# State-space stage of a fused model kernel: unrolled token-major chunk units in place of channel-major sequence turns

**Profiler page.** One profiled execution on the slowest core, in us unless ns is written; L12 is line 12 of the kernel. 1 busy time (PEld: TensorE's weight loads), 2 busy tenths in 40 slices (PEclk: granted clock), 3 DMA queues, 4 the chain that ended last, 5 costly groups with the idle time before them and its releaser, 6 DMA issues. The chain is left out here.

```text
span 1942.5 us, 31340 instructions
## 1 busy us (share of the span) xinstructions
PE 1453.4 (75%) x9931; PEld 908.2 (47%) x9931; DVE 1225.1 (63%) x3171; ACT 986.3 (51%) x2106; POOL 719.6 (37%) x738
## 2 busy tenths in 40 slices
PE   3378787288999999999999985348888888750785
PEld 1144444155666666666665554114334433340674
DVE  5788884777777777777777773455555555351564
ACT  4655553466766776666777763343223332150442
POOL 1377775433333333333333330222221122145365
PEclk9666867599999999999999997667878777655897
DMA  1000000111111111111111010430000000002320
GB/s 50 1 1 1 1 1 24 69 26 27 25 26 26 26 26 23 24 26 26 26 26 25 21 23 12 142 94 6 6 1 5 5 0 0 0 1 79 88 59 15
DMA packets 45000, 51.76 MB, mean 27 GB/s; under 512 B 21025, under 2 KB 32163, under 8 KB 44722
## 3 DMA queue, kind: packets, MB, share of 16 engines
q1 hardware_dynamic: 42066, 43.53, 8.6%
q0 software_dynamic: 2784, 6.35, 1.0%
HBM read 17.15 MB, written 11.97 MB: 15 GB/s over the span
## 5 line engine op out<-in xcount | busy, mean ns | idle before, releaser
L938 ACT ACTIVATE a_prob<-a_psS,a_nmax,a_rc 128x128 f32<-128x128 f32 x512 | 192.2, 456 | 123.4 <-DVE a_nmax L1095 121.1
L1023 POOL TENSOR_TENSOR a_qr<-a_cq,a_sq_rot 128x512 f32<-128x512 f32 x64 | 81.5, 1273 | 336.2 <-DVE a_sq_rot L1070 336.2
L773 PE MATMUL a_psA<-s_wqkv,a_hT 128*128 128x512 f32 x384 | 187.9, 627 | 18.0 <-issue 16.6
L1093 DVE TENSOR_REDUCE a_mraw<-a_psS 128x4 f32<-128x512 f32 x128 | 87.8, 686 | 101.3 <-PE a_psS L791 99.6
L1471 POOL TENSOR_TENSOR s_Cdec<-s_dec,s_xc 64x512 f32<-64x512 f32 x32 | 42.4, 1324 | 220.6 <-ACT s_dec L1439 220.6
L427 POOL TENSOR_TENSOR s_root<-s_ss,con_sb 128x4 f32<-128x4 f32 x104 | 104.7, 1007 | 31.4 <-DVE s_ss L384 27.7
L773 PEld LDWEIGHTS a_psA<-s_wqkv,a_hT 128*128 128x128 f32 x384 | 70.5, 197 | 95.9 <-issue 94.1
L520 PE MATMUL s_psY<-s_hC,con_sb 128*128 128x320 f32 x208 | 112.7, 648 | 0.0
L1026 POOL TENSOR_TENSOR a_ck<-a_ck,a_sk_rot 128x512 f32<-128x512 f32 x64 | 81.7, 1276 | 75.5 <-DVE a_sk_rot L1070 75.5
L836 PE MATMUL a_psA<-a_v_skew,a_probT 128*64 128x65 f32 x1024 | 85.2, 226 | 30.6 <-issue 25.5
L867 PE MATMUL a_psT<-a_fnT,s_up 128*128 128x512 f32 x192 | 97.9, 634 | 12.3 <-issue 8.3
(11 more groups left out here) (277 smaller groups left out, 3971.8 us busy)
## 6 DMA issues: line engine op xcount, KB each, us to landing
a_v_skew<-a_v SPq DMA_DIRECT2D x112, 130.0 KB, 2.4
by_expert<-s_pad SPq DMA_DIRECT2D x1, 5050.5 KB, 29.1
e_blk<-by_expert SPq DMA_DIRECT2D x39, 129.5 KB, 2.2
s_wts<-ew SPq DMA_DIRECT2D x8, 515.0 KB, 7.7
a_ft<-y_tok SPq DMA_DIRECT2D x16, 128.0 KB
s_xin<-xn_tok SPq DMA_DIRECT2D x8, 256.0 KB, 2.3
a_ft<-y_tok SPq DMA_DIRECT2D x16, 127.0 KB
s_wqkv<-wqkv SPq DMA_DIRECT2D x1, 1536.0 KB, 8.3
```

The source lines that it names most:

```text
L773: pe.matmul(psA[:, i, :], h, w["wqkv"][:, layer(n), i, :], start=True, stop=True).then_inc(sem, 1)
L938: last = act.activation(prob[:, r, p, :], psS[:, r, p * P:(p + 1) * P], ACT.Exp, bias=nmax[:, r, p:p + 1], scale=rc[:, k % 4, h:h + 1])
L1093: step(dve, dve.tensor_reduce(mraw[:, r, :], psS[:, r, :].rearrange("p (h c) -> p h c", h=PAIRS), AX.X, ALU.max, negate=True), S.mraw, 2 * ...
```

**Timings so far.**

| quantity | value |
|---|---|
| median of the timed runs | 1949.55 us (1949.24 to 1954.4) |
| the profiled execution | 1944.3 us, its span 1942.5 us |
| PE busy, whole span | 1453.4 us (75%) |
| DVE busy, whole span | 1225.1 us (63%) |
| ACT busy, whole span | 986.3 us (51%) |
| POOL busy, whole span | 719.6 us (37%) |
| granted TensorE clock, mean | 0.838 |

**Computes.**

```python
x, Bm, Cm = split(silu(causal_conv4(xBC) + conv_b), [256, 320])   # z, xBC, dt = split(X @ W_in.T)
xh = x.reshape(b, l, NHEADS=4, HEADDIM=64);  dt = softplus(dt + dt_bias)
dA = jnp.exp(dt * -jnp.exp(A_log))
dBx = jnp.einsum('blh,bln,blhp->blhpn', dt, Bm, xh)

def step(h, inp):
    dA_t, dBx_t, C_t = inp
    h = h * dA_t[:, :, None, None] + dBx_t
    y = jnp.einsum('bhpn,bn->bhp', h, C_t)
    return (h, y)

_, ys = jax.lax.scan(step, h0, ...)
y = (ys + D[None, None, :, None] * xh).reshape(b, l, D_INNER)
y = y * jax.nn.silu(z)
y = y * jax.lax.rsqrt(jnp.mean(y * y, axis=-1, keepdims=True) + EPS) * norm_w
return y @ W_out.T
```

**Change tried.** Stage 2 is rewritten; everything else stays. The hardware loop becomes 38 unrolled steps (FRONT = 5 ahead of the first unit). In step k TensorE opens unit k + 1, does the body of unit k, and finishes unit k - 1. Double buffers hold R, E, M, Xdt, Xs and Btok. The output lies token-major: M is the stationary operand and Xdt the moving one, the skip term D * x is a matmul with a diagonal matrix, and the carried state enters as one matmul of C with the state of all heads, 256 columns wide, multiplied by a [128, 4] decay afterwards on VectorE. Those decays, and the ones for Xs and the state, come once for a sequence from three matmuls with 16 columns each and one Exp of [128, 48]; the [64, 512] sums in psC, their Exp and the GpSimd product Cdec are gone. B and C are projected and convolved together in 128 partitions (3 groups in place of 4), and the convolution reads PSUM with no copy to SBUF; C is then moved to partitions 0 to 63 by a DMA. Gating moves to GpSimd, the mean square to a Square with accumulation on ScalarE, and the inverse root to Ln and Exp. Each unit has two transposes of its gated output, a copy, and its own output projection. The lines below are the new ones; what they replace is in the listing above.

```diff
+        diagD = sb("diagD", [P, 2, P])
...
+        Cs = sb("Cs", [SSTATE, 2, SEQ])
...
+        UNITS2, FRONT = BATCH * TILES, 5
+        steps = range(-FRONT, UNITS2 + 1)
...
+            def front(b, f):
+                if f == 0:
+                    pe.wait_ge(S.xT, b + 1)
+                    at_least(pe, S.silu, silus(b - 1, SIL_Z01))
                     for j in range(TILES):
+                        last = pe.matmul(psA[:, 1, j * SHEADS:(j + 1) * SHEADS], xT[:, tok(j)], win[:, WC - SHEADS:WC],
+                                         start=True, stop=True, skip_group_check=True)
                     last.then_inc(S.dtp, 1)
+                    pe.matmul(psA[:, 0, :], win[:, 2 * INNER:2 * INNER + P], xT[:, :], start=True, stop=True).then_inc(S.pBC, 1)
+                if f == 1:
+                    pe.wait_ge(S.a, b + 1)
+                    pe.wait_ge(S.u, b + 1)
+                    for i, sums in enumerate((tri, strict, con["ones"])):
+                        last = pe.matmul(psA[:, 1, i * 16:(i + 1) * 16], sums[:, 0:P], a[:, b, :, :], start=True, stop=True,
+                                         skip_group_check=True)
+                    last.then_inc(S.cum, 1)
+                    pe.wait_ge(S.conv, 3 * b + 1)
+                    pe.matmul(psA[:, 0, :], win[:, INNER + P:2 * INNER], xT[:, :], start=True, stop=True).then_inc(S.px1, 1)
+                if f == 2:
+                    pe.wait_ge(S.dec, b + 1)
+                    pe.matmul(psA[:, 1, :], win[:, INNER:INNER + P], xT[:, :], start=True, stop=True).then_inc(S.px0, 1)
+                    pe.wait_ge(S.conv, 3 * b + 2)
+                    project_z(b, 0, 2, S.pz23)
+                if f == 3:
+                    pe.wait_ge(S.conv, 3 * b + 3)
+                    project_z(b, 1, 0, S.pz01)
+            def project_z(b, bank, first, sem):
+                for i in range(2):
+                    last = pe.matmul(psA[:, bank, i * INNER:(i + 1) * INNER], xT[:, tok(first + i)], win[:, 0:INNER],
+                                     start=True, stop=True, skip_group_check=True)
+                last.then_inc(sem, 1)
+            def open_unit(k):
+                b, c = divmod(k, TILES)
+                q, t = b % 2, tok(c)
+                pe.wait_ge(S.R, k + 1)
+                at_least(pe, S.E, k)
+                pe.matmul(psE[:, :], strict[:, :], R[:, k % 2, :, :], start=True, stop=True).then_inc(S.seg, 1)
+                pe.wait_ge(S.silu, silus(b, SIL_X0))
+                at_least(pe, S.Xdt, k)
+                at_least(pe, S.Btok, k)
+                for h in range(2):
+                    pe.transpose(psX[:, h * P:(h + 1) * P], xc[:, q, X0 + h, t], con["ident"])
+                pe.transpose(psX[:, 2 * P:2 * P + SSTATE], xc[0:SSTATE, q, BC, t], con["ident"][0:64, 0:64]).then_inc(S.xtok, 1)
+                pe.wait_ge(S.C, 16 * (b + 1))
+                at_least(pe, S.Gm, k)
+                pe.matmul(psG[:, 0:P], xc[0:SSTATE, q, BC, t], Cs[:, q, t], start=True, stop=True,
+                          skip_group_check=True).then_inc(S.G, 1)
+            def body(k):
+                b, c = divmod(k, TILES)
+                q, t = b % 2, tok(c)
+                if c < TILES - 1:
+                    pe.wait_ge(S.Xs, k + 1)
+                    pe.wait_ge(S.Btok, k + 1)
+                    at_least(pe, S.state, states(k - 1))
+                    pe.matmul(psS[0:SSTATE, 0:INNER], Btok[:, k % 2, :], Xs[:, k % 2, :, :], start=True, stop=True,
+                              skip_group_check=True).then_inc(S.St, 1)
+                at_least(pe, S.y, k)
+                if c:
+                    pe.wait_ge(S.state, states(k - 1))
+                    pe.matmul(psY[:, INNER:2 * INNER], Cs[:, q, t], state[:, (c - 1) % 2, :, :], start=True, stop=True,
+                              skip_group_check=True)
+                pe.wait_ge(S.Xdt, k + 1)
+                pe.wait_ge(S.M, k + 1)
+                for r in range(2):
+                    pe.matmul(psY[:, r * P:(r + 1) * P], xc[:, q, X0 + r, t], diagD[:, r, :], start=True, stop=False,
+                              skip_group_check=True)
+                    for h in (2 * r, 2 * r + 1):
+                        last = pe.matmul(psY[:, h * HD:(h + 1) * HD], M[:, k % 2, h, :], Xdt[:, k % 2, h, :], start=False,
+                                         stop=True, skip_group_check=True)
+                last.then_inc(S.Y, 1)
+            def transpose_gated(k):
+                pe.wait_ge(S.yg, k + 1)
+                at_least(pe, S.ytok, k)
+                for h in range(2):
+                    last = pe.transpose(psT[:, h * P:(h + 1) * P], yg[:, k % 2, h * P:(h + 1) * P], con["ident"])
+                last.then_inc(S.yt, 1)
+            def project_out(k):
+                pe.wait_ge(S.yT, k + 1)
+                for h in range(2):
+                    last = pe.matmul(psT[:, 2 * P:3 * P], ygT[:, h, :], wout[:, h, :], start=h == 0, stop=h == 1, skip_group_check=True)
                 last.then_inc(S.out, 1)
+            for k in steps:
+                s, f = divmod(k + FRONT, TILES)
+                if is_unit(k + 1):
+                    open_unit(k + 1)
+                if f == 0 and is_seq(s):
+                    transpose_input(s)
+                if is_unit(k - 1):
+                    transpose_gated(k - 1)
+                if is_unit(k):
+                    body(k)
+                if is_seq(s):
+                    front(s, f)
+                if is_unit(k - 1):
+                    project_out(k - 1)
...
+            def inverse_root(k):
+                act.wait_ge(S.yg, k + 1)
+                step(act, act.activation(junk[:, :], yg[:, k % 2, :], ACT.Square, accum_out=ssq[:, k:k + 1]), S.sq, k + 1)
+                step(act, act.activation(lrs[:, k:k + 1], ssq[:, k:k + 1], ACT.Ln, bias=eps[:, :], scale=1.0 / INNER), S.rl, k + 1)
+                act.activation(rs[:, k:k + 1], lrs[:, k:k + 1], ACT.Exp, scale=-0.5).then_inc(S.rs, 1)
...
+            def decays(b):
+                act.wait_ge(S.cum, b + 1)
+                act.activation(decs[:, b, :, :, :].rearrange("p i j h -> p (i j h)"), psA[:, 1, 0:48], ACT.Exp).then_inc(S.dec, 1)
...
+            for k in steps:
+                s, f = divmod(k + FRONT, TILES)
+                if is_unit(k + 1):
+                    decay(k + 1)
+                if f == 0 and is_seq(s):
+                    copy_input(s)
+                if is_unit(k - 1):
+                    copy_gated(k - 1)
+                if is_unit(k + 1):
+                    copy_B(k + 1)
+                if is_unit(k - 1):
+                    inverse_root(k - 1)
+                if f == 0 and is_seq(s):
+                    softplus(s)
+                if f == 1 and is_seq(s):
+                    decays(s)
+                if f == 3 and is_seq(s):
+                    gates(s)
         @block.gpsimd
         def _(pool):
...
+            def decayed_state(k):
+                b, c = divmod(k, TILES)
+                pool.wait_ge(S.state, states(k - 1))
+                pool.tensor_tensor(sm[:, :, :], state[:, (c - 1) % 2, :, :], spread(decs[0:SSTATE, b, 2, c, :], 2, HD),
+                                   ALU.mult).then_inc(S.smul, 1)
+            def gate(k):
+                b, c = divmod(k, TILES)
+                pool.wait_ge(S.y, k + 1)
+                at_least(pool, S.yt, k - 1)
+                at_least(pool, S.sq, k - 1)
+                pool.tensor_tensor(yg[:, k % 2, :], y[:, :], zs[:, b % 2, c, :], ALU.mult).then_inc(S.yg, 1)
+            for k in steps:
+                if is_unit(k) and k % TILES in (1, 2):
+                    decayed_state(k)
+                if is_unit(k + 2):
+                    masked_steps(k + 2)
+                if is_unit(k):
+                    gate(k)
...
+            def convolve(b, i):
+                g, bank, made, which = ((BC, 0, S.pBC, SIL_BC), (X1, 0, S.px1, SIL_X1), (X0, 1, S.px0, SIL_X0))[i]
+                first = (b * 3 + i) * (TAPS - 1)
+                src = psA[:, bank, :]
+                dve.wait_ge(made, b + 1)
+                at_least(dve, S.silu, silus(b - 1, which))
+                step(dve, dve.tensor_scalar(acc[:, g, :], src, cw[:, g, TAPS - 1:TAPS], cw[:, g, TAPS:TAPS + 1],
+                                            ALU.mult, ALU.add), S.taps, first + 1)
                 for t in range(1, TAPS):
+                    ins = dve.scalar_tensor_tensor(out=acc[:, g, t:], in0=src[:, 0:SEQ - t], scalar=cw[:, g, TAPS - 1 - t:TAPS - t],
+                                                   in1=acc[:, g, t:], op0=ALU.mult, op1=ALU.add)
                     if t < TAPS - 1:
                         step(dve, ins, S.taps, first + (t + 1))
                     else:
                         ins.then_inc(S.conv, 1)
...
+            def advance(k):
+                c = k % TILES
+                dve.wait_ge(S.St, states(k))
+                at_least(dve, S.Y, k)
+                add = per_head(psS[0:SSTATE, 0:INNER])
```

(192 more changed lines are left out.)

138 lines of the change are left out of this document (25 added, 113 removed).

**After the run.** New time over old: 0.9146, so faster.

The kernel after takes 1789.1 us (median of 3 runs, 1772.68 to 1791.49) against 1949.55 us before. The ratio is 0.9146, with a 95% interval of 0.9059 to 0.9233: about 160 us less. The prediction had 1830 us. The profiled executions are one of the kernel before at 1944.3 us and the slowest of the three of the kernel after (1791.5 us), so their spans lie 152.8 us apart.

A forecast was written before the change was run, and what follows sets the result against it. TensorE was taken to limit stage 2; about 50 us of work, 40 of idle time and 30 of clock made 120 us off (12.3 to 8.6 us a unit), giving 1830 us, 8 in 10 between 1790 and 1880.

The forecast's parts named there:

- hides its waits: Stage 2, TensorE: with M, Xs and state made a step ahead, most idle time comes back, 40 us.
- The clock term: Stage 2, TensorE: a steadier PE lifts the granted clock from 0.8 to nearly 0.9, another 30 us.
- The tail was held equal: Outside the stage 2 stretch: prologue and tail stay about equal.
- The work term: Stage 2, TensorE: removed sums and state matmuls, less the added passes, leave about 50 us less PE work.
- the narrower head products: Stage 2, TensorE: 256 head passes move 64 columns in place of 128, 10 us saved.
- The skip passes and transposes: Stage 2, TensorE: four skip passes and two transposes add about 0.85 us a unit, or 27 us.
- VectorE was expected close behind PE: Stage 2: VectorE at 6 to 7 us a unit comes close behind PE's 8 to 8.5.
- The other side: Stage 2: finer units chain the engines, period 13.2 us, time 1980 us; slower had a chance of 0.03.

**Why the prediction was right on the mechanism and short on the size.**

**What the time hung on.** The prediction said that TensorE limits the state-space stage on both sides, that the rewrite takes away work of TensorE, hides its waits by a look-ahead of one unit, and so also lifts its clock. All three showed. The stage was measured from its first Exp of the decays to its last, one in each of 32 units (chunks of 128 tokens). That stretch fell by 143.7 us, from 12.3 to 7.6 us a unit: 53 us of TensorE (PE) work at full speed, 46 us of idle time, 44 us of low clock. The main cause of the gain is not the work alone but the order together with it. With 87 us of work, the all-ones sums (psC) and the carried-state products, taken out of the kernel before, in its old order, the time fell by only 39 us. With the new kernel's instructions and no look-ahead, it was 1861.9 us, 73 us over the 1789.1 us of the new kernel and still 85 us under the kernel before. The convolution and E of the same unit then stand ahead of Xs, and PE was idle for 50.9 us of the stretch in place of 13.4. What the other parts of the rewrite gave, such as the gating and closing unit by unit, no run tells apart.

**The clock term was mis-sized, and most of the miss inside the stage is there.** The prediction had the clock rise from 0.8 to nearly 0.9 and give back 30 us. The mean clock rose only from 0.79 to 0.86, but the price of the low clock fell from 77 to 33 us, which is 44 us. It is paid on the busy time alone: PE was busy at half clock for 154 us before and for 66 us after, and loses half of each. The prediction had read from two stretches of the kernel before that an idle PE costs clock. Those did not show it, as the clock was 0.84 where PE was busy 31.65 of 40 us and 0.77 where it was busy 36.05. The filled border, told next, does.

The clock did not rise further because of the one wait that the new order leaves: at each border between sequences PE stands for up to 1.8 us for the Silu of the last convolved group, and mostly runs at 1.2 GHz for 7 to 14 us behind it. With that wait filled by products that nobody reads the clock was 1.00 and the time 1759.1 us, 30 us less, although PE had 15 us more to do. With projections and convolution one step earlier it was 1753.6 us. The Trainium skill, "TensorE: Matmul & The Clock Gate", Part 1, says that the throttled state is the default and that activity releases it; the filled border agrees.

**The tail was held equal and shrank by 7.5 us.** Before, the last sequence was gated, squared, summed and projected as a whole after its last chunk; now only its last unit is left to close. So the 32.8 us between the 120 us forecast and the 152.8 us between the spans are 14 us of clock, 9 outside the stretch, 6 of idle time (46 us where 40 were forecast) and 3 of work, up to rounding. The medians fell by 160 us, 8 us more than the spans of the two traced executions.

**The work term held, in part by luck.** The prediction forecast 50 us less PE work; measured at full speed, as busy time times granted clock in slices of 1 us, it was 244 minus 191, or 53 us. But it had counted the sums and carried-state products by their busy time, 93 us, a part of which was the price of the low clock, and had left out the 112 passes that added the squares (13.5 us busy by their group), which ScalarE now does. It had put 10 us on the narrower head products, the products of M and Xdt in each head. Two places in the traces, both at a granted clock of 1.00, show their size. Before, in the timeline of PE (start, duration):

```profile
1416.52 0.40 PE L1390 MATMUL s_psY<-s_M,s_Xdt 128*64 128x128 f32 x2
1416.86 0.43 PE L1392 MATMUL s_psY<-s_Cdec,s_state 64*64 64x128 f32 x2
1417.21 0.43 PE L1390 MATMUL s_psY<-s_M,s_Xdt 128*64 128x128 f32 x2
```

after:

```profile
1407.34 0.70 PE L1367 MATMUL s_psY<-s_state,s_Cs 64*128 64x256 f32 x2
1407.97 0.49 PE L1372 MATMUL s_psY<-s_diagD,s_xc 128*128 128x128 f32 x2
1408.30 0.56 PE L1375 MATMUL s_psY<-s_Xdt,s_M 128*128 128x64 f32 x4
1408.69 0.44 PE L1372 MATMUL s_psY<-s_diagD,s_xc 128*128 128x128 f32 x2
1408.96 0.56 PE L1375 MATMUL s_psY<-s_Xdt,s_M 128*128 128x64 f32 x4
1409.36 1.08 PE L1325 MATMUL s_psA<-s_xT,s_win 128*128 128x512 f32 x2
```

A pair of passes took 0.35 us before, for M as for the carried state, so 16 passes took 2.9 us. After, four passes with 64 moving columns take 0.39 us, and the carried state, the skip term and all head products together take 2.02 us (1407.34 to 1409.36). The eight head passes of a unit thus take 0.79 us in place of 1.4 in three units of four. In the first unit of a sequence, which has no carried state, they took 0.59 us before, also at full clock:

```profile
1308.92 0.66 PE L1390 MATMUL s_psY<-s_M,s_Xdt 128*64 128x128 f32 x8
```

There the new ones are the slower ones. By these prices the stretch saved an estimated 13 us, near the 10 us forecast. But the narrower width alone does not give it: the new passes took 0.10 us each, the wide ones of the row above 0.07.

**A price was read from the wrong row, and the error was small.** The skip passes and transposes were priced by eight head passes that took 1.12 us, 0.14 us each. That place ran at a clock of 0.50, which should make passes slow. In the later chunks of the same kernel, at the same low clock, the same pass took twice that, 0.31 us: there the head's carried-state pass into the same output rows comes between. With the carried-state passes taken out, the later chunks had the quick ones too, six in 0.53 us at full clock (1319.73 to 1320.26):

```profile
1319.73 0.60 PE L1387 MATMUL s_psY<-s_M,s_Xdt 128*64 128x128 f32 x6
1320.26 0.44 PE L1361 MATMUL s_psX<-con_sb,s_xc 128*128 128x128 f32 x2
```

So the pass between is the cause. The quick heads write partitions 0 to 63 and 64 to 127 in turn. The Trainium skill, "TensorEngine Tiling (Array Packing)", Key Properties, says that different tiles of the array can run weight loads and matmuls in parallel; the 0.14 us against 0.31 us at the same clock agree. The new passes use the whole array and take about 0.14 to 0.18 us each at full clock, 0.97 us a unit and not 0.85. The low clock of the row and its quick passes had nearly cancelled.

The passes of a later chunk at low clock (before):

```profile
1428.23 0.63 PE L1390 MATMUL s_psY<-s_M,s_Xdt 128*64 128x128 f32 x2
1428.79 0.69 PE L1392 MATMUL s_psY<-s_Cdec,s_state 64*64 64x128 f32 x2
1429.41 0.69 PE L1390 MATMUL s_psY<-s_M,s_Xdt 128*64 128x128 f32 x2
```

**VectorE was expected close behind PE, at 6 to 7 us a unit.** It was busy 5.2 us a unit (160.5 us in 31) and set no pace: with projections and convolution one step earlier, 36 us more of PE work raised the time by 30 us.

**The other side** needed a chain between the engines that makes a unit take 13.2 us. Even with the look-ahead taken out a unit took 10.0 us (309.8 in 31), so that case was far off.

What stays open: whether the carried-state pass slowed the head passes around it by writing the same half of the output or by having 64 rows and not 128. No run separates the two.

**What to carry to other kernels.**

Split a stage's time on TensorE into work at full clock, idle time and what the low clock costs, from slices short enough that a slice has one clock, and price each of the three: taking work out of a stage whose order makes TensorE wait returns mostly as waiting and low clock, while with the operands made a step ahead, and no recurring wait left, work put in counted nearly in full (36 us of it, 30 us of time). A short wait that recurs is worth more than its length, and filling it with useless products is a quick test of that. Before pricing a pass by another, look at its granted clock and at which part of the array and of the output it uses.

**What the runs showed of the hardware.**

- A standstill of TensorE of about 1.8 us (12.3 us in 7) was followed by 7 to 14 us at a granted clock of 0.50, at 6 of 7 borders; filled with work, at none. The times lay 19 us apart over three runs with the border waits, and 1.2 us over four with them filled.
- Adding 36 us of TensorE work gave 1784.7 us, within the 1772.7 to 1791.5 us without it, where waits and low clock were there to be filled, and 30 us more where they were not.
- Head passes of 128 x 128 took 0.14 us each at a clock of 0.50 (0.07 at 1.00) when only heads of the two output halves followed each other, against 0.31 us (0.18 at 1.00) where a carried-state pass with 64 rows into the same half came between.
